# Transposed x read from memory instead of transposed on TensorE, with y kept in x's room

### What is the reference?

```python
# LN(x) = (x - mean) / sqrt(var + 1e-5), over the last axis
Q = (LN(x) @ Wq.T).reshape(32, 256, 16, 16)          # 16 heads of 16
K, V = split((ctx @ Wkv.T).reshape(32, 77, 2, 16, 16))
attn = softmax(einsum('bqhd,bkhd->bhqk', Q, K) * 0.25)
y = x + einsum('bhqk,bkhd->bqhd', attn, V).reshape(32, 256, 256) @ Wo.T
f = LN(y)
shared = square(relu(f @ Ws1)) @ Ws2
logits = f @ Wr                                       # 8 experts, top 2
prob = trunc(softmax of the two largest logits)       # nonzero only at exactly 1
out = y + shared + sum over experts of prob * square(relu(f @ W1[e])) @ W2[e]
```

### Which lines change?

From the fourth batch on, x is loaded a second time from a transposed copy that the host lays out (`xt`), into a ring of three tiles. GpSimd computes 1/std by row as before; the sync engine stores those 256 numbers to memory and loads them back as one row broadcast to all partitions, and GpSimd multiplies the transposed tile by it into `xnT`. The first three batches keep the transposes. `y` is written over `x` in `X`, and the four buffers `yb` and the copy `keep_y` are gone. The orders of all engines are rewritten: the first step is written out by hand, the loop starts at step 1, and the statistics of x run one batch further ahead (`w`). The separating semaphore increments `stand_alone` are left out of the loop.

```diff
+FIRST_XT = 3
-        step(*(s + n for n in (3, 2, 1, 0, -1, -2, -3)))
+        step(*(s + n for n in (4, 3, 2, 1, 0, -1, -2, -3)))
...
+    rs_d = nc.dram_tensor("rs_scratch", (2, S), FP32, kind="Internal").ap()
-        yb = sb("yb", [P, 4, 2, D])
+        xT = sb("xT", [P, 3, 2, S])
+        rsb = sb("rsb", [P, 2, S])
...
 # sync engine
+            def load_xt(b):
+                sp.dma_start(xT[:, b.k % 3, :, :], xt_d[:, b.k, :, :]).then_inc(xt_in[b.k % 3], DMA)
+
+            def store_scales(b):
+                sp.wait_ge(rs_ready, b.at(1, 1) - FIRST_XT)
+                if b.k >= FIRST_XT + 2:
+                    sp.wait_ge(rs_in[b.par], scales_of(b) - DMA)
+                sp.dma_start(rs_d[b.par].rearrange("(p t) -> p t", p=P), rs1[:, b.par, :]).then_inc(rs_stored[b.par], DMA)
+
+            def load_scales(b):
+                sp.wait_ge(rs_stored[b.par], scales_of(b))
+                sp.wait_ge(xnT_ready, b.at(1, 1) - 2)
+                sp.dma_start(rsb[:, b.par, :], rs_d[b.par:b.par + 1, :].to_broadcast([P, S])).then_inc(rs_in[b.par], DMA)
...
+            def step(w, l, a, m, c, d, f, g):
+                if 2 <= c.k <= LATE + 1:
                     sp.wait_ge(kt_stored, c.k * PARTS * DMA)
+                if l.exists:
+                    store_scales(l)
                 if m.exists:
+                    sp.wait_ge(s_done, (c - 1).at(6, 6))
...
                     load_kst(m)
+                if l.exists:
+                    load_scales(l)
+                if m.exists:
                     sp.wait_ge(qt_stored[m.par], m.at2(PARTS * DMA))
                     stack_q(m)
...
 # GpSimd
+            def row_scales(b):
...
+                nc.gpsimd.tensor_scalar(ve1[:, :], mv1[:, :, 1], EPS, 1.0, ALU.add, ALU.mult).then_inc(scale1, 1)
...
+                nc.gpsimd.tensor_tensor(rs1[:, b.par, :], ve1[:, :], mhalf[:, :], ALU.pow).then_inc(scale1, 1)
+                pool.wait_ge(scale1, b.at(2, 2))
+                pool.sem_inc(rs_ready, 1)
+
+            def scale_transposed(b):
+                pool.wait_ge(xt_in[b.k % 3], (b.k // 3) * DMA)
+                pool.wait_ge(rs_in[b.par], scales_of(b))
+                pool.wait_ge(q_done, (b - 1).at(1, 1))
+                halves = lambda t: t.rearrange("p k (t q) -> p k t q", t=2)
+                nc.gpsimd.tensor_tensor(halves(xnT[:, :, :]), halves(xT[:, b.k % 3, :, :]),
+                                        rsb[:, b.par, :].rearrange("p (q t) -> p t q", t=2).unsqueeze(1).to_broadcast([P, 2, 2, P]),
+                                        ALU.mult).then_inc(xnT_ready, 1)
-            def keep_y(f):
-                pool.wait_ge(y_ready, f.at(1, 1))
-                stand_alone(pool)
-                nc.gpsimd.tensor_copy(X[:, bass.ds(f.index() * 2, 2), :], yb[:, f.k % 4, :, :]).then_inc(y_kept, 1)
...
 # GpSimd's step
                 if f.exists:
                     scale_y(f)
                 if l.exists:
-                    diagonal_keys(l)
-                    scale_x(l)
-                if f.exists:
-                    keep_y(f)
+                    scale_transposed(l)
+                if w.exists:
+                    row_scales(w)
                 if m.exists:
                     split_v(m)
+                if l.exists:
+                    diagonal_keys(l)
...
 # ScalarE's step
-                if a.exists:
-                    x_copied(a)
...
 # VectorE: y in place of x
-                nc.vector.tensor_tensor(yb[:, d.k % 4, :, :], bank[:, 0:2 * D].rearrange("p (j c) -> p j c", j=2),
+                nc.vector.tensor_tensor(X[:, bass.ds(d.index() * 2, 2), :], bank[:, 0:2 * D].rearrange("p (j c) -> p j c", j=2),
                                         X[:, bass.ds(d.index() * 2, 2), :], ALU.add).then_inc(y_ready, 1)
...
 # TensorE's step; the first step (batch 0) is written out ahead of it
+                if c.exists:
+                    scores(c, 0)
+                    scores(c, 1)
                 if m.exists:
...
                     maxima_scores(m, 2)
...
-                    x_transposed(a)
...
+                    queries(a)
+                if d.exists:
+                    if g.exists:
+                        pe.wait_ge(hT_ready, g.at(1, 1))
...
+                    outputs_transposed(d, M0)
+                if c.exists:
+                    scores(c, 2)
+                    values(c, 0)
                 if m.exists:
                     pe.wait_ge(max_ready, m.at(4, 3))
                     maxima_scores(m, 3)
+                if c.exists:
+                    values(c, 1)
+                    scores(c, 3)
+                if g.exists:
...
+                    second_product(g)
                 if m.exists:
                     maxima_transposed(m)
...
-            schedule(pe, step, 0, NB)
+            schedule(pe, step, 1, NB)
...
 # host
+        "xt": x.reshape(NB, S, 2, P).transpose(3, 0, 2, 1),
```

More of the change, by code:

```diff
@@ L224, in build @@
         x_in = sem2("x_in")
+        xt_in = [sem(f"xt_in{n}") for n in range(3)]
+        rs_ready, rs_stored, rs_in = sem("rs_ready"), sem2("rs_stored"), sem2("rs_in")
         zc_in = sem2("zc_in")
@@ L268, in build, with scales_of @@
         g_hT, g_y = sem("g_hT"), sem("g_y")
+        def scales_of(b):
+            return ((b.k - FIRST_XT) // 2 + 1) * DMA
         def stand_alone(eng):
@@ L341, in _ @@
                 load_x(b + 2)
+            for b in (b0 + 3, b0 + 4):
+                load_xt(b)
+            sp.wait_ge(x_in[0], 2 * DMA)
+            load_x(b0 + 4)
             sp.wait_ge(qh_ready, 1)
@@ L362, in _ @@
             store_q(b1, ql, 1)
-            def step(l, a, m, c, d, f, g):
-                if isinstance(c.i, int) and 2 <= c.k <= LATE:
+            load_kst(b1)
+            sp.wait_ge(qt_stored[1], PARTS * DMA)
+            stack_q(b1)
+            sp.wait_ge(x_in[1], 2 * DMA)
+            load_x(b0 + 5)
+            store_scales(b0 + 3)
+            load_scales(b0 + 3)
+            sp.wait_ge(v_done, 1)
+            sp.dma_start(zc[:, 0, :], zz_d[:, 2, :]).then_inc(zc_in[0], DMA)
+            sp.wait_ge(xnT_ready, 4)
@@ L366, in step @@
+            load_xt(b0 + 5)
+            sp.wait_ge(qh_ready, 3)
+            store_q(b0 + 2, qh, 0)
+            store_q(b0 + 2, qh, 2)
+            sp.wait_ge(ql_ready, 3)
+            store_q(b0 + 2, ql, 1)
+            store_maxima(b1)
+            def step(w, l, a, m, c, d, f, g):
+                if 2 <= c.k <= LATE + 1:
                     sp.wait_ge(kt_stored, c.k * PARTS * DMA)
-                if c.k == NKC:
-                    sp.wait_ge(kt_stored, NKC * PARTS * DMA)
+                if l.exists:
+                    store_scales(l)
@@ L391, in step @@
[L391 to L395, removed]
                 if a.exists:
                     sp.wait_ge(qh_ready, a.at(1, 1))
-                    stand_alone(sp)
                     store_q(a, qh, 0)
@@ L405, in step @@
                     store_maxima(m)
-            schedule(sp, step, 0, NB)
+                if 1 <= c.k <= LATE:
+                    for n in range(PARTS):
+                        store_keys(c.k, n)
+                nx = w + 1
+                if nx.exists:
+                    sp.wait_ge(x_in[nx.par], (nx - 2).at2(DMA))
+                    load_x(nx)
+                if a.exists:
+                    sp.wait_ge(v_done, (a - 2).at(1, 1))
+                    sp.dma_start(zc[:, a.par, :], zz_d[:, a.k, :]).then_inc(zc_in[a.par], DMA)
+                if g.exists:
+                    store_output(g)
+                if nx.exists:
+                    sp.wait_ge(xnT_ready, (nx - 3).at(1, 1))
+                    load_xt(nx)
+            schedule(sp, step, 1, NB)
             for k in range(NB - 3, NB):
@@ L530, in _, with step @@
             split_v(Batch(0, 0))
+            row_scales(Batch(0, 3))
             diagonal_keys(Batch(0, 2))
-            def step(l, a, m, c, d, f, g):
+            diagonal_keys(Batch(0, 3))
+            scale_transposed(Batch(0, 3))
+            row_scales(Batch(0, 4))
+            split_v(Batch(0, 1))
+            split_keys(1)
+            def step(w, l, a, m, c, d, f, g):
                 if f.exists:
@@ L536, in step @@
                 if l.exists:
-                    diagonal_keys(l)
-                    scale_x(l)
-                if f.exists:
-                    keep_y(f)
+                    scale_transposed(l)
+                if w.exists:
+                    row_scales(w)
                 if m.exists:
                     split_v(m)
-                if isinstance(c.i, int) and c.k < LATE:
+                if l.exists:
+                    diagonal_keys(l)
+                if c.k < LATE:
                     split_keys(c.k + 1)
-            schedule(pool, step, 0, NB)
+            schedule(pool, step, 1, NB)
             f = Batch(0, NB - 2)
             scale_y(f)
-            keep_y(f)
             scale_y(f + 1)
-            keep_y(f + 1)
             pool.wait_ge(flag_ready, 1)
@@ L658, in _, with step @@
```

(155 more changed lines are left out.)

85 lines of the change are left out of this document (22 added, 63 removed).

### What did one profiled run look like?

How to read it: one execution, slowest core, us unless ns; L and a number is a source line. 1 busy time by engine, 2 the same in 40 slices (tenths; PEclk the granted TensorE clock), 3 DMA queues, 4 the chain that set the end, 5 groups by cost and what they waited for, 6 DMA issues and landing times.

```text
span 415.0 us, 12941 instructions
## 1 busy us (share of the span) xinstructions
PE 397.9 (96%) x4330; PEld 344.5 (83%) x4330; DVE 376.1 (91%) x889; ACT 333.2 (80%) x691; POOL 273.9 (66%) x429
## 2 busy tenths in 40 slices
PE   8898899999999999999999999999999999998993
PEld 4566799888988898888988999888988999886772
DVE  6968989999999999999999999999999999987677
ACT  2468888888888888888888888888888888888841
POOL 5684788888886666776666666776666666733311
PEclk9999999999999999999999999999999999999999
DMA  8676678887676656666766466666666556554001
GB/s 273 191 163 158 164 165 213 213 213 191 164 185 160 145 129 159 166 167 150 173 147 144 102 162 165 168 168 164 159 145 144 143 134 152 143 142 99 28 28 51
DMA packets 131938, 63.59 MB, mean 153 GB/s; under 512 B 39808, under 2 KB 131296, under 8 KB 131872
## 3 DMA queue, kind: packets, MB, share of 16 engines
q1 hardware_dynamic: 130576, 61.08, 59.5%
q10 hardware_dynamic: 1296, 1.68, 1.2%
HBM read 35.04 MB, written 24.81 MB: 144 GB/s over the span
## 4 chain that ended last, share of the span: by engine, by line
PE 87%; DVE 6%; issue 2%; ACT 2%; POOL 2%; DMA 1%; DVEq 0%; POOLq 0%; ACTq 0%
PE M L1143 20%; PE M L1155 13%; PE psO L1102 12%; PE M L1134 10%; PE psS L1083 9%; PE psA L1114 8%; PE M L1191 6%; PE M L1185 2%; PE psA L1127 2%; PE psA L1128 2%; PE psA L1121 2%; DVE nm L871 1%; DMA X<-in_x 1%; DVE st L879 1%; ACT ph L582 1%
## 5 line engine op out<-in xcount | busy, mean ns | idle before, releaser
L862 DVE TENSOR_TENSOR pl<-psS,ph 128x512 f16<-128x512 f32 x192 | 120.9, 643 | 19.2 <-ACT psS L584 17.7
L582 ACT ACTIVATE ph<-psS,sscale 128x512 f16<-128x512 f32 x192 | 123.8, 645 | 2.4 <-PE psS L1083 2.3
L584 ACT ACTIVATE psS<-psS,sscale 128x512 f32<-128x512 f32 x192 | 118.5, 617 | 0.0
L871 DVE TENSOR_REDUCE nm<-psA 128x8 f32<-128x616 f32 x126 | 97.8, 776 | 4.6 <-PE psA L1114 3.7
L499 POOL TENSOR_TENSOR kbd<-kth,headmask 128x616 f16<-128x616 f16 x64 | 76.6, 1218 | 2.7 <-ACT kth L569 2.5
L1102 PE MATMUL psO<-vh,ph 128*128 128x34 f16 (+1 forms) x704 | 73.2, 178 | 1.7 <-DVE pl L862 1.6
L1102 PE MATMUL psO<-vh,pl 128*128 128x34 f16 (+1 forms) x704 | 72.7, 177 | 0.0
L1102 PE MATMUL psO<-vl,ph 128*128 128x34 f16 (+1 forms) x704 | 72.6, 177 | 0.0
L481 POOL TENSOR_TENSOR vm<-vf,vmask 128x336 f32<-128x336 f32 x32 | 24.3, 759 | 70.9 <-ACT vf L606 70.5
L1102 PEld LDWEIGHTS psO<-vh,ph 128*128 128x128 f16 x704 | 61.0, 96 | 5.8 <-DVE pl L862 2.6
L1083 PE MATMUL psS<-qst,kst 128*128 128x256 f16 x352 | 63.9, 271 | 0.0
(11 more groups left out here) (139 smaller groups left out, 806.5 us busy)
## 6 DMA issues: line engine op xcount, KB each, us to landing
qst<-qt_scratch SPq DMA_DIRECT2D x32, 288.0 KB, 3.5
X<-in_x SPq DMA_DIRECT2D x32, 256.0 KB, 4.5
qt_scratch<-qh SPq DMA_DIRECT2D x64, 128.0 KB, 2.4
out<-ost SPq DMA_DIRECT2D x32, 256.0 KB, 3.1
qst<-qt_scratch SPq DMA_DIRECT2D x32, 240.0 KB, 4.4
qt_scratch<-ql SPq DMA_DIRECT2D x32, 128.0 KB, 2.6
zc<-in_zz SPq DMA_DIRECT2D x32, 90.0 KB, 4.2
qst<-mh SPq DMA_DIRECT2D x32, 88.0 KB, 2.7
```

The costliest lines, as they stand in the source:

```text
L582: nc.scalar.activation(ph[:, e, 0:n, :], src, ACT.Exp, scale=sscale[:, 0:1])
L584: nc.scalar.activation(src, src, ACT.Exp, scale=sscale[:, 0:1]).then_inc(ph_ready, 1)
L862: nc.vector.tensor_tensor(pl[:, e, 0:n, :], psS[e][:, 0:n * S].rearrange("p (n q) -> p n q", n=n), ph[:, e, 0:n, :], ALU.subtract).then_in ...
L871: nc.vector.tensor_reduce(nm[:, t, 8 * h:8 * h + 8].rearrange("p (g h) -> p g h", g=2), src, AX.X, ALU.max, negate=True).then_inc(max_read ...
```

### How long did it take before?

| | |
|---|---|
| time, median of 3 runs | 418.06 us (417.0 to 418.45) |
| profiled execution: its own time, its span | 416.78 us, 415.0 us |
| TensorE busy | 397.9 us (96%) |
| VectorE busy | 376.1 us (91%) |
| ScalarE busy | 333.2 us (80%) |
| GpSimd busy | 273.9 us (66%) |
| memory transfers | 63.59 MB, mean 153 GB/s |
| granted TensorE clock, mean | 0.999 |

### What did the forecast say?

TensorE was taken to bound the middle of the run, with VectorE close behind. 418.06 us less 12.8 us for the transposes plus 2.3 us given back made 407.6 us; predicted 407.5 us, range 403.5 to 414 us.

### Did it help?

New time over old: 1.140, so slower.

The changed kernel takes 475.72 us (median of 4 runs, 473.59 to 479.69) against 417.53 us of the kernel before measured beside it: 1.140 times as long, 95% interval 1.132 to 1.148, or 58.2 us more. The prediction was 407.5 us, 403.5 to 414 us.

A forecast was written before the change was run, and what follows sets the result against it.

The forecast's parts named there:

- TensorE sets the pace: Mid-run, the chain of waits crosses each 11.66 us batch on TensorE alone, so time taken off TensorE shortens the run.
- the transposes are worth 12.8 us less 2.3 us: Dropping x's four transposes saves 0.44 us in each of 29 batches; 0.08 us a batch is lost to waits with VectorE.
- the next limit: VectorE, busy 11.01 us of each 11.66 us batch, would be at 98% with TensorE at 11.22 us.
- The start, which I took as unchanged: The first batch, now written out by hand, was taken to cost the same time as before.
- two in a row within one batch; the slack of one batch should hold them: Added store and broadcast load of 1/std, landing after 4.5 and 2.7 us, were to fit in one batch's slack.
- The landing of the small store: In each batch from the fourth, the small store of 1/std was expected to land after 2.7 us.
- The way to a slower time: Sync queue's wait for stored scales delays stacked queries: 0.55 us in 29 batches, 16 us, giving 421 us; slower 0.10.

### Why was the prediction wrong?

The main cause of the 58.2 us: the way of 1/std through memory, that is, the small store and the broadcast load behind it. The same kernel without them (one execution, the 1/std left out of the result) takes 409.95 us instead of 475.72 us, so the way costs 65.8 us and the rest of the change gains 8 us.

**TensorE sets the pace, and the transposes are worth 12.8 us less 2.3 us: right for the step, where the way through memory is taken out.** I put the new step at 11.66 - 0.44 + 0.08 = 11.30 us; without the store and the load it measured 11.30 us (the step before, measured the same way, 11.57 us, so the gain is 0.27 us and not 0.36). VectorE, which I feared as the next limit, was busy 323.52 of 340 us, while TensorE's longest wait for it there was 0.6 us. The start, which I took as unchanged, was not: the maxima of the second batch were issued at 36.57 us, against 32.75 us before. The forecast of 407.6 us is 2.4 us from that kernel's 409.95 us.

**A store and a load "two in a row within one batch; the slack of one batch should hold them": this is the step that failed.** I asked whether 1/std would reach GpSimd in time. I did not ask what the sync engine would do meanwhile: it takes its work in one order, and stood still for 61.7 us in 26 waits until the store had landed. Behind it stood the loads of the stacked queries and the store of the maxima, for which TensorE then waited 50.6 us. I also left out that this queue's work would no longer fit: late in the run a step of it was 8.85 us of issues, 2.68 us of that wait and small gaps, 12.13 us, against the 11.30 us that TensorE needs. Nothing in the prediction added up that queue's step, though the trace of the kernel before had every issue in it. In the first nine steps, with the keys to store and their landing to wait for, the step was 14.67 us. The start also lost: the maxima of the second batch were issued at 43.83 us, against 36.57 us without the way. Together (43.83 - 36.57) + 9 x (14.67 - 11.23) + 21 x (12.51 - 11.30) = 7.3 + 31.0 + 25.4 = 63.7 us, which is, but for rounding, the whole distance of the two profiled executions (473.59 and 409.95 us).

The kernel issues the load only when the store has landed, and the trace shows the wait, 61.7 us. The Trainium skill, page "DMA: Bandwidth & Descriptors", section "Two DMAs through the same engine are not ordered", says that the issuing engine has to wait for the first transfer's semaphore before it issues one that depends on it. So the wait cannot be dropped where the data must be fresh.

**The landing of the small store was mis-sized.** I took 2.7 us from the broadcast store of the maxima. The store of 1/std, 1 KB in 128 pieces of 8 bytes, took 4.7 us at the median and 2.6 us at the least, and the load behind it 4.5 us. The Trainium skill, page "DMA: Bandwidth & Descriptors", section "Anatomy of one DMA — SWDGE (gpsimd) path", puts the cost that doesn't depend on size at about 2 us for transfers that GpSimd issues, most of it the confirmation that the last byte has landed. This store is issued by the sync engine; its shortest landing is near that figure, its median well above it.

**And the wait is not all of it.** With the load taking the row stored one batch earlier, so that this wait vanishes and every transfer stays, the kernel still took 451.17 us: 24.5 us back, 41.2 us not. Of those, the store alone costs 18.7 us (428.64 us), nearly all of it in the first nine steps, and the load alone 17.3 us (427.25 us), in those steps and at the start, where the one store that is left is waited for. With the store, the load of keys behind it landed after 4.4 us; with the load alone after 3.0 us, with neither after 3.1 us. In those nine steps the sync queue had little room even without the way: summed from the timeline (pauses of under 0.06 us included), it issued for 9.1 us of a step of 11.23 us, and it waited some 1.5 us a step for stored keys to land. With the load taking the older row it issued for 11.2 us of a step of 13.97 us, though the store and the load take only 0.34 us each to issue. Why 1 KB makes the landings behind it later, and the issues longer, is open.

**The way to a slower time was named, at a tenth of the chance, and priced too low.** I named the sync queue's order, in which the wait for the stored scales holds up what stands behind it, and priced it at 0.55 us a step, 16 us in all. The wait measured 2.4 us on average (61.7 us in 26 waits). Without it 24.5 us came back, so it is the right mechanism for that part of the 65.8 us and not for the rest.

**A second loop lay just behind.** GpSimd works out the next 1/std behind the scaling that waits for the load, so store, load, scaling and next store form a loop. In the changed kernel it wasn't the one that held: with the two operations exchanged it took 471.88 us. With both transfers moved to ScalarE's queue, the loop showed as 12.96 us from store to store and the time was 450.69 us; ScalarE itself then stood still for 23.8 us in 14 waits until the store had landed. With that, the exchange, and the store issued at the head of ScalarE's step, four executions took 434.41 to 445.36 us. So moving the issue did not save the idea. The profiled one of these (445.36 us) lies 35.4 us above the kernel without the way: 25 us in the first nine steps, where the waits for stored keys rose from 13.2 to 24.8 us, and 12 us later, less 2 us at the start. Most of the later part is a price of the exchange: GpSimd's scaling now stands behind a 1/std that waits for VectorE's statistics, and from 160 to 400 us TensorE's queries waited 7.7 us in 17 times for the scaled tile. Why the stored keys land later is not shown.

The new orders are not to blame for the 58.2 us: they are all in the kernel of 409.95 us. With the transposes put back and the orders kept, the kernel took 429.94 us; that edit puts the transposes at the head of the step, where TensorE waits for the copy, so it doesn't price the orders by themselves.

### What carries over to other kernels?

Where one engine issues nearly all transfers in a fixed order, add up its step as one does for a compute engine: every issue, and every wait for a landing, in a row. A store that a load in the same queue must wait for belongs at least one step ahead of that load, with other work between them, and even then a small store can delay what stands behind it (here the time was still 451.17 us). When a value goes out to memory and comes back, follow the loop to its own start: what must have happened before the next store can be issued? An exchange that opens such a loop can put another wait in its place, so read the waits again after it.

### What did the runs show of the hardware?

A store of 1 KB in 128 pieces of 8 bytes took 4.7 us to land at the median, as long as a load of 256 KB in the same run (4.6 us). With such a store alone added to each step (4.1 us to land), the load of keys issued right behind it landed after 4.4 us, against 3.1 us without it.

Moving transfers to another engine's queue didn't keep the others clear of them: with the store and the load in ScalarE's queue, the maxima stored by the sync engine landed after 4.5 us, against 2.8 us without the way. The Trainium skill, page "DMA: Bandwidth & Descriptors", section "Issuing engines are not separate DMA queues", says that transfers run on the same 16 DMA engines and interleave, whichever engine started them; the landings agree.

An issue in the sync queue was not of constant length: the second load of stacked queries took 1.47 us at 338.47 us and 0.51 us elsewhere in the same trace.

TensorE's granted clock fell where TensorE stalled. In the changed kernel TensorE did nothing from 40 to 50 us, with a wait of 11.6 us for the maxima of the second batch; from 44 to 56 us the clock was 0.50, the lower of its two levels (1.2 of 2.4 GHz), and from 58 us on, with TensorE at work again, 1.00:

```profile
44.00:50.00 6.00, 0.00 (x0) 0.00 (x0) 0.00 (x0) 0.00 (x0) 3.51 (x6) 0.50 0.53 105
50.00:56.00 6.00, 5.18 (x17) 4.04 (x18) 2.09 (x3) 2.60 (x5) 0.07 (x1) 0.50 0.53 121
```

From 40 to 380 us it was 0.94 on average, against 1.00 before. The same 4214 matmuls kept TensorE busy 404.3 us in the kernel after and 388.5 us without the way, so up to 15.8 us of the loss passed through a slower TensorE. What it would be at a full clock wasn't tried.
